# Layer 1 attention logits by one product over a block-diagonal operand, and earlier gate activations, in a fused graph network

## The edit

The row and column terms of X become one product: its stationary operand is `rows`, whose lines 0 to 23 hold the three parts of one term of each head and whose lines from 64 on are ones; its moving operand is `by_head`, 8 heads of 128 columns, whose lines 0 to 23 select the head (constant) and whose lines 64 to 87 hold the other term, spread block-diagonally by head. VectorE writes these lines for every graph (`spread_heads`), from the transposed terms, which R now puts on lines 32 to 55. In the gates, ScalarE's two activations of bank `gates_rz` wait for the products of gates r and z alone, and `hn` for its own bank; `pre` and `dd` share the memory of `hn`, and `nn` that of `tr`. The scheduler's durations follow, and the leanings have other values.

```diff
-            task("act", ("gates_u", g, c), 1074, of("pe", "gates_u", g, c, GATES - 1), of("dve", "biases"), *last)
-            task("dve", ("gates_u", g, c), 800, of("act", "gates_u", g, c, lag=LAT - 358), *last[:1])
+            task("act", ("gates_rz", g, c), 720, of("pe", "gates_u", g, c, 1), of("dve", "biases"), *last)
+            task("act", ("gates_hn", g, c), 360, of("pe", "gates_u", g, c, GATES - 1), of("act", "gates_rz", g, c, lag=0))
+            task("dve", ("gates_u", g, c), 800, of("act", "gates_hn", g, c), *last[:1])
...
+                if layer == 1:
+                    deps += [of("dve", "spread", q, u // 2)]
...
+                        task("dve", ("spread", q, k), SPREAD, me("act") if not k else of("pe", "att", q, POS[n][1, "X", 2 * k - 1], 0))
...
-        tr, tz, hn, pre, nn, dd = ([sb(f"{n}_{c}", [P, TOK]) for c in range(KC)]
-                                   for n in ("tr", "tz", "hn", "pre", "nn", "dd"))
+        tr, tz, hn = ([sb(f"{n}_{c}", [P, TOK]) for c in range(KC)] for n in ("tr", "tz", "hn"))
+        pre, nn, dd = hn, tr, hn
...
-                if gate == GATES - 1:
+                if gate:
                     last.then_inc(gates_filled[c], 1)
...
                     k, half = divmod(u, 2)
+                    pe.wait_ge(spread[s], nth(q, k, graphs=1))
                     row = rows[s][:, k, :]
                     pe.matmul(bank[:], ident_b[:], neg1[p][:, g0 + k, :].unsqueeze(1).to_broadcast([P, HU, P]),
                               start=True, stop=False, skip_group_check=True)
-                    pe.matmul(bank[:], row, sel16[:, HU * half:HU * (half + 1), :].rearrange("r a b -> r (a b)"),
-                              start=False, stop=False, skip_group_check=True)
-                    for h in range(HU):
-                        last = pe.matmul(bank[:, h * P:(h + 1) * P], sel16[:, H + HU * half + h, :], row,
-                                         start=False, stop=(h == HU - 1), skip_group_check=True)
-                    return last
+                    return pe.matmul(bank[:], row, by_head[s][:, HU * half:HU * (half + 1), :].rearrange("r a b -> r (a b)"),
+                                     start=False, stop=True, skip_group_check=True)
...
-                act.wait_ge(gates_filled[c], g + 1)
+                act.wait_ge(gates_filled[c], 2 * g + 1)
+                if g:
+                    act.wait_ge(h_ready[c], g)
                 act.activation(tr[c][:], bank3(gates_rz[c], 2)[:, 0, :], ACT.Tanh, bias=half_b[:, c:c + 1], scale=0.5)
+                act.activation(tz[c][:], bank3(gates_rz[c], 2)[:, 1, :], ACT.Tanh,
+                               bias=half_b[:, KC + c:KC + c + 1], scale=0.5).then_inc(z_ready[c], 1)
+
+            def gate_hn(g, c):
+                act.wait_ge(gates_filled[c], 2 * (g + 1))
                 act.activation(hn[c][:], bank3(gates_ih[c], 2)[:, 1, :], ACT.Identity,
                                bias=half_bh[:, 2 * KC + c:2 * KC + c + 1], scale=0.5).then_inc(r_hn_ready[c], 1)
-                if g:
-                    act.wait_ge(e_ready[c], g)
-                act.activation(tz[c][:], bank3(gates_rz[c], 2)[:, 1, :], ACT.Tanh,
-                               bias=half_b[:, KC + c:KC + c + 1], scale=0.5).then_inc(z_ready[c], 1)
...
+            def spread_heads(q, k):
+                s = STREAM[q]
+                if k:
+                    dve.wait_ge(att_filled[s], filled(q, at(q, 1, "X", 2 * k - 1)))
+                else:
+                    dve.wait_ge(*drained(q, at(q, 1, "R")))
+                side = slice(SIDE, SIDE + 3 * H)
+                dve.tensor_tensor(by_head[s][2 * SIDE:2 * SIDE + 3 * H], rows[s][side, k, :].unsqueeze(1).to_broadcast([3 * H, H, P]),
+                                  pick[side, :].unsqueeze(2).to_broadcast([3 * H, H, P]), ALU.mult).then_inc(spread[s], 1)
```

More of the change, by code:

```diff
@@ L36 @@
 SLOPE = 0.2
+SIDE = 32
 EPS = 1e-5
@@ L107 @@
 FILL = 0.9
+SPREAD = 640
 SMALL_PRODUCT = 56
@@ L110 @@
 IDENT_READY = 1600
-LEAN = [[1849060, -783638, -6515738], [2535094, -2783905, -5768258], [-313736, 67244, -2168820], [-7035160, -520822, 2302105], [3816452, -6511932, -2603951], [-5834053, 2796377, -2453728], [1243313, 702122, 2404943], [-2659354, 1428812, 2228406], [-427301, -4355595, -3233944]]
-PAIR_LEAN = [-20024, 596435, -2109744, -2212246, -7189736, 2699971, -47706, -6363526]
+LEAN = [[3505192, 1323662, 3533998], [-176409, 1823834, -687768], [-354849, 1933329, -557987], [4591622, -1682697, 4805929], [-1103892, -3418229, -3211323], [1097614, 1761322, -4730848], [1262091, 1058116, -322778], [-3160081, 297944, 968655], [-501656, 2202938, -2689880]]
+PAIR_LEAN = [-926363, -422883, -420423, -897646, -987105, 1859500, -1642307, -3186762]
 LOADS = (["wT_0", "wih_0", "wih_1", "wih_2", "xT_0", "vectors", "whh_0", "whh_1", "whh_2", "x_0", "adj_0", "xT_1", "x_1", "adj_1", "wT_1", "wT_2", "bias1"]
@@ L222, in tasks @@
                     if g:
-                        deps += [of("dve", "gates_u", g - 1, c), of("act", "gates_u", g - 1, c)]
+                        deps += [of("dve", "gates_u", g - 1, c), of("act", "gates_rz", g - 1, c)]
                         deps += [of("pe", "gates_h", g - 1, KC - 1, GATES - 1, lag=0)]
@@ L303, in tasks @@
                 deps += [att("dve", (2, "X", 0), 2)]
-            spent = {"T": cost(0, 218), "P": 748 if layer == 1 else 718, "R": cost(20, 56), "X": 690 if layer == 1 else cost(20, 168),
+            spent = {"T": cost(0, 218), "P": 748 if layer == 1 else 718, "R": cost(20, 56), "X": 450 if layer == 1 else cost(20, 168),
                      "Y": 436 if layer == 1 else cost(0, 109), "O": 660, "A": 218 if layer == 1 else cost(0, 432)}[kind]
@@ L322, in tasks @@
                 drain[b] = me("act")
+                if layer == 1:
+                    for k in range(n):
+                        task("dve", ("spread", q, k), SPREAD, me("act") if not k else of("pe", "att", q, POS[n][1, "X", 2 * k - 1], 0))
             elif kind == "X" and layer == 1:
@@ L385, in leaning @@
         return LEAN[q][CONTENT[ITEMS[q][2]][j][0] - 1]
-    if what in ("norm0", "apply0"):
+    if what in ("norm0", "apply0", "spread"):
         return LEAN[arg[0]][0]
-    if what in ("agg", "gates_h", "gates_u", "gru", "split", "turn"):
+    if what in ("agg", "gates_h", "gates_u", "gates_rz", "gates_hn", "gru", "split", "turn"):
         return PAIR_LEAN[SLOTS[arg[0]][0]]
@@ L483, in graph_layers @@
         ident_b = sb("ident_b", [P, P], BF16)
-        pick16 = sb("pick16", [6 * H, 2 * H])
+        pick = sb("pick", [P, H])
         pick2 = sb("pick2", [6, 2])
-        sel16 = sb("sel16", [P, 2 * H, P], BF16)
         sel2 = sb("sel2", [P, 2, P], BF16)
@@ L531, in graph_layers @@
         terms, rest = (per_stream(n, lambda n: [P, n, 2 * H]) for n in ("terms", "rest"))
+        by_head = per_stream("by_head", lambda n: [P, H, P], BF16)
         parts, rows = (per_stream(name, lambda n: [P, n, P], BF16) for name in ("parts", "rows"))
@@ L579, in graph_layers @@
             sems(n, NSTR) for n in ("att_filled", "xT_hi_ready", "parts_ready", "mtop_ready", "summed", "prob_ready"))
-        exp_ready, less_ready, y0_ready, added, normed, stored = (
-            sems(n, NSTR) for n in ("exp_ready", "less_ready", "y0_ready", "added", "normed", "stored"))
+        exp_ready, less_ready, spread, y0_ready, added, normed, stored = (
+            sems(n, NSTR) for n in ("exp_ready", "less_ready", "spread", "y0_ready", "added", "normed", "stored"))
         att_drained = [sems(f"att_drained_{s}", len(banks[s])) for s in range(NSTR)]
@@ L690, in _ @@
                 settle(pool.memset(parts[s][:], 0.0))
+                settle(pool.memset(rows[s][:], 1.0))
             def split_x(p):
@@ L749, in cut_terms @@
                 pool.wait_ge(*drained(q, at(q, layer, "P", n - 1)))
[L750 to L757, removed]
+                if layer == 1:
+                    sides = "p n (s h) -> p n s h"
+                    src = terms[s][:, 0:n, :].rearrange(sides, s=2)
+                    left = rest[s][:, 0:n, :].rearrange(sides, s=2)
+                    to = [parts[s][:, 0:n, 0:2 * SIDE].rearrange(sides, s=2)[:, :, :, H * a:H * (a + 1)] for a in range(3)]
+                else:
+                    src, left = h2[s][:, 0:n, D:L2C], rest[s][:, 0:n, 0:2]
+                    to = [parts[s][:, 0:n, 2 * a:2 * (a + 1)] for a in range(3)]
+                settle(pool.tensor_copy(to[0], src))
+                settle(pool.tensor_tensor(left, src, to[0], ALU.subtract))
+                settle(pool.tensor_copy(to[1], left))
+                pool.tensor_tensor(to[2], left, to[1], ALU.subtract).then_inc(parts_ready[s], 1)
             def less_one(q):
@@ L1089, in attend @@
                 if kind == "R":
-                    act.activation(flat(rows[s][:, 0:n, :]), bank[:, 0:n * P // 2].bitcast(BF16), ACT.Copy).then_inc(drained(q, j)[0], 1)
```

(20 more changed lines are left out.)

## The program it belongs to

```python
h = (x @ proj_kernel + proj_bias).reshape(b, n, H, C_HEAD)
lf = jnp.einsum('bnhc,hc->bnh', h, attn_fst)
ls = jnp.einsum('bnhc,hc->bnh', h, attn_snd)
logit = lf[:, :, None, :] + ls[:, None, :, :]
logit = jax.nn.leaky_relu(logit, negative_slope=ALPHA)
logit = jnp.where(G[..., None] == 1, logit, NEG_INF)
attn = jax.nn.softmax(logit, axis=2)
out = jnp.einsum('bijh,bjhc->bihc', attn, h)
```

```python
gi = inp @ w_ih.T + b_ih; gh = h @ w_hh.T + b_hh
r = jax.nn.sigmoid(i_r + h_r); z = jax.nn.sigmoid(i_z + h_z)
n = jnp.tanh(i_n + r * h_n)
return (1.0 - z) * n + z * h
```

## Where the time went without the edit

| | |
|---|---|
| time, median of 3 runs | 423.34 us (423.21 to 423.46) |
| the profiled execution | 423.63 us, span 421.8 us |
| TensorE busy, PE | 404.5 us (96%) x3619 |
| VectorE busy | 263.8 us (63%) |
| ScalarE busy | 272.4 us (65%) |
| GpSimd busy | 179.6 us (43%) |
| fill products (L843), 50 to 350 us | 0.37 us of PE |
| fill products (L843), 350 us to the end | 7.14 + 8.67 + 4.55 us of PE |
| X, 128-column products (L975) | 128, 219 ns each, starting 101.5 us to 373.6 us |
| idle of PE before the transposes of R (L960) | 3.2 us in 8 waits, on GpSimd's `parts` |
| granted TensorE clock, cores | 0.995 to 0.998 |

### One profiled run, no edit

How to read it: one execution, slowest core, us unless ns; L and a number is a source line. 1 busy time by engine, 2 the same in 40 slices (tenths; PEclk the granted TensorE clock), 3 DMA queues, 4 the chain that set the end, 5 groups by cost and what they waited for, 6 DMA issues and landing times.

```text
span 421.8 us, 9836 instructions; the slowest of 8 cores (419.2 to 421.8 us)
## 1 busy us (share of the span) xinstructions
PE 404.5 (96%) x3619; PEld 378.2 (90%) x3637; DVE 263.8 (63%) x676; ACT 272.4 (65%) x792; POOL 179.6 (43%) x425
## 2 busy tenths in 40 slices
PE   7999999999999999999999999999999999999993
PEld 6889999998889999999999899899999997888882
DVE  4676554458457565675655483948556576678864
ACT  2433544346896653664599765557687589998793
POOL 1022324345305753555544152474734333238575
PEclk9999999999999999999999999999999999999997
DMA  7840000022000000220000000000000000000002
GB/s 196 235 132 2 2 1 2 2 62 64 2 2 2 0 2 7 57 64 2 26 27 2 2 2 2 2 2 2 25 27 3 2 0 2 2 2 2 2 2 101
DMA packets 6815, 11.26 MB, mean 27 GB/s; under 512 B 880, under 2 KB 2288, under 8 KB 6768
## 3 DMA queue, kind: packets, MB, share of 16 engines
q1 hardware_dynamic: 6768, 10.63, 8.6%
HBM read 8.53 MB, written 2.10 MB: 25 GB/s over the span
## 4 chain that ended last, share of the span: by engine, by line
PE 69%; POOL 7%; DVE 7%; ACT 6%; DMA 5%; issue 3%; SPq 2%; POOLq 0%; DVEq 0%
PE gates_rz L785 9%; PE gates_rz L786 8%; PE gates_rz L787 8%; PE gates_ih L785 5%; PE gates_ih L787 4%; PE gates_ih L786 4%; PE node_bank L861 3%; PE att_bank L998 3%; DMA bias<-in_proj_b 3%; PE att_bank L1023 2%; PE node_bank L913 2%; PE att_bank L785 2%; PE att_bank L803 2%; PE att_bank L1006 2%; PE att_bank L975 2%
## 5 line engine op out<-in xcount | busy, mean ns | idle before, releaser
L706 POOL TENSOR_TENSOR dd<-h_feat,nn 128x256 f32<-128x256 f32 x48 | 35.9, 754 | 92.0 <-ACT nn L1071 91.9
L785 PE MATMUL gates_rz<-h_hi,whh_hi 128*128 128x256 f32 x192 | 57.9, 302 | 0.8 <-issue 0.8
L785 PE MATMUL gates_rz<-u_hi,wc_hi 128*128 128x256 f32 x192 | 57.0, 297 | 0.1
L1060 ACT ACTIVATE tr<-gates_rz,half_b 128x256 f32<-128x256 f32 x48 | 22.6, 470 | 49.6 <-PE gates_ih L787 49.2
L786 PE MATMUL gates_rz<-h_lo,whh_hi 128*128 128x256 f32 x192 | 53.7, 280 | 0.0
L787 PE MATMUL gates_rz<-h_hi,whh_lo 128*128 128x256 f32 x192 | 53.7, 280 | 0.0
L786 PE MATMUL gates_rz<-u_lo,wc_hi 128*128 128x256 f32 x192 | 53.6, 279 | 0.0
L787 PE MATMUL gates_rz<-u_hi,wc_lo 128*128 128x256 f32 x192 | 53.6, 279 | 0.0
L1100 ACT ACTIVATE prob<-prob,mtop 128x128 f32<-128x128 f32 x128 | 49.8, 399 | 2.0 <-DVE mtop L1309 1.6
L1309 DVE TENSOR_REDUCE mtop<-prob 128x4 f32<-128x512 f32 (+2 forms) x50 | 28.4, 571 | 27.4 <-ACT prob L1095 27.1
L1243 DVE SCALAR_TENSOR_TENSOR pre<-tr,hn 128x256 f32<-128x256 f32 x48 | 21.4, 446 | 37.9 <-ACT hn L1061 37.9
(11 more groups left out here) (243 smaller groups left out, 1305.8 us busy)
## 6 DMA issues: line engine op xcount, KB each, us to landing
h_feat<-in_xT SPq DMA_DIRECT2D x8, 256.0 KB, 6.0
x_in<-in_x SPq DMA_DIRECT2D x8, 256.0 KB, 6.8
out<-result SPq DMA_DIRECT2D x7, 256.0 KB, 2.0
adj_in<-in_adj SPq DMA_DIRECT2D x8, 128.0 KB, 6.6
y<-in_wT SPq DMA_DIRECT2D x2, 256.0 KB, 5.7
xn<-in_wih SPq DMA_DIRECT2D x2, 256.0 KB, 6.2
y<-in_whh SPq DMA_DIRECT2D x2, 256.0 KB, 7.2
below<-in_wih SPq DMA_DIRECT2D x1, 256.0 KB, 3.5
```

What stands on the lines that cost most here:

```text
L706: pool.tensor_tensor(dd[c][:], h_feat[r][:, c, :], nn[c][:], ALU.subtract).then_inc(d_ready[c], 1)
L785: pe.matmul(o, w_hi, x_hi, start=start, stop=False, skip_group_check=True)
L1060: act.activation(tr[c][:], bank3(gates_rz[c], 2)[:, 0, :], ACT.Tanh, bias=half_b[:, c:c + 1], scale=0.5)
```

## On the chip

The kernel now needs 1.4% more time.

The changed kernel takes 429.09 us (median of 4 runs, 428.85 to 429.52) against 423.32 us for the kernel before in the same session: a ratio of 1.0137, with a 95% interval of 1.012 to 1.0155. That is 5.8 us slower, where 5 us faster was forecast.

A forecast was written before the change was run, and what follows sets the result against it. TensorE was taken to bound the kernel from 50 to 350 us, with ScalarE busy nearly throughout after that. 423.3 - 6.0 (fewer products) + 1.0 (tail delay) = 418.3 us, range 415.5 to 421.3 us.

The forecast's parts named there:

- the 18 us of spreads: VectorE, one added operation per graph: 16 times 1.1 us, covered by gate products while TensorE bounds the kernel.
- four small products per X: TensorE, layer 1 logits: four 128-column products fewer per X, 26 x 0.23 = 6.0 us off; six in the tail bring nothing.
- one spread by 1.1 us: VectorE, 1024 columns on 24 lines: at most 1.1 us, from passes of 571 ns (512 columns) and 446 ns (256).
- the longer way to the first logits: Tail, from transposed terms to first logits: the added operation delays ScalarE, 1 us more.
- the earlier gate activations and the shared temporaries: Gates: they move waits that TensorE hardly sees, as layer 0 leaves it no idle time; counted as nothing.
- strongest way to a slower time: Tail ScalarE delayed two or three us for each of three streams, gate products stalled: 425 us; slower by over 0.2%: 0.07.

## Review

### Why the prediction was wrong

The forecast was 418.3 us (415.5 to 421.3), and the changed kernel took 429.09 us against 423.32 us. The main cause is the VectorE operation that spreads one logit term by head: 16 operations of 1.22 us, which cost about 9 us of the kernel's time (9.4 by the ratios to the kernel before, 8.9 by the medians). With them left out and all else in place the kernel took 419.84 us; with them at half their columns, 422.59 us.

Point by point:

- The prediction said that the 18 us of spreads fall on an engine with over a third of its time free and that, while TensorE bounds the kernel, the gate products cover them; it put their cost there at nothing. This is the step that failed. The same spread written where nothing reads it, with nothing of TensorE waiting for it, still gave 428.87 us, so the cost is the operation's time in VectorE's queue and not the new dependence. VectorE's idle time lies in waits for other engines between operations of a fixed order (46 us of it for ScalarE's `hn`, 15 us for GpSimd's part of the new state); behind the spread stand operations that close a gate step or feed the next products, and one that is ready while the spread runs starts up to 1.2 us late. TensorE's recorded waits ahead of the mask products of the logits are 3.2 us in the attention banks with the spread and 0.0 us without, and those ahead of the node products 2.0 and 0.9 us. These differences are about half of the cost; that the rest lies in gaps too short for the records to show is argued, not shown. The cost isn't proportional either: the first 0.68 us of each operation cost 2.8 us in all, the next 0.53 us cost 6.5 us. The scheduler had been told 0.64 us. That an order made for 1.2 us would win back the rest wasn't tried.
- The prediction took four small products per X off TensorE at 0.23 us, 26 of the 32 X in the stage that TensorE bounds, one for one: 6.0 us, and nothing in the tail, that is behind layer 0. This term was too large, and partly in the wrong place. With the order kept and no spread in either kernel, one product instead of five, with its operand's set-up, was worth 4.1 us (423.94 to 419.84 us; 4.5 us by the ratios). By the profiles only 1.9 us of it (at most some 3.6 us, allowing for the clock) came ahead of the end of layer 0, and 1.6 us behind it, where the prediction had said that a shorter product is worth nothing. Also, 23 of the 32 and not 26 start ahead of layer 0's last gate product in the kernel before.
- The prediction bounded one spread by 1.1 us. It took 1.217 us alone, and up to 1.80 us beside GpSimd: 20.1 us in all and not 18. By the Trainium skill, page VectorE: DVE Perf Modes, section on the TRN2 errata, an fp32 `tensor_tensor` addition of N columns takes (N + 151) / 0.96 ns; an estimate by it for this multiplication of a bf16 and an fp32 operand is 1224 ns for 1024 columns and 691 ns for 512. The trace agrees within 1.2%, with 1217 ns and 683 ns. The 571 ns on which the bound rests were the mean of three shapes. By shape, the trace of the kernel before has 679 ns for 512 columns and 412 ns for 256, and a straight line through the two gives 1213 ns for 1024:

```profile
L1309 DVE TENSOR_REDUCE mtop<-prob 128x4 f32<-128x512 f32 x32 | 21.6, 679 | 17.1 <-ACT prob L1095 16.9
L1309 DVE TENSOR_REDUCE mtop<-prob 128x2 f32<-128x256 f32 x14 | 5.8, 412 | 9.8 <-ACT prob L1095 9.7
```

- The prediction gave the tail 1 us for the longer way to the first logits. The sign was right and the size too small: from layer 0's last gate product to the end it was 71.5 us with the spread and 69.2 us without, 2.3 us. Against the kernel before (73.9 us) the tail got shorter, because the new order and the new gates took 3.1 us off it; they put 3.2 us ahead of it.
- The prediction counted nothing for the earlier gate activations and the shared temporaries. That was right for the temporaries: memory of their own changed 423.94 to 423.96 us. The new order and the gates together, with the old logits, cost 0.9 us.

The forecast's strongest way to a slower time put the delay in the tail's ScalarE and in gate activations that wait for the previous state. The tail's part exists, 2.3 us, though which engine carries it isn't shown; the second part doesn't show (423.94 against 423.96 us). The larger part, 6.4 us, lay ahead of the tail, where the prediction had seen no cost. By the ratios: order and gates +0.9, single product -4.5, first half of the spread +2.8, second half +6.5 us, together +5.8 us.

### What to carry to other kernels

An engine's free share is no room for new work where its queue is in order and feeds a recurrence: ask what stands behind the new operation, and who waits for that. Where a schedule is built from estimated durations, measure a new operation's duration, by its shape and not by a mean over several shapes, before the order is made; here the scheduler was told 0.64 us, an operation of 0.68 us cost 2.8 us in all, and one of 1.22 us about 9 us. To price such a term, keep the order, shorten or drop the operation alone, and compare with that kernel and not with the one before: the tail looked 2.4 us shorter against the kernel before and was 2.3 us longer for the spread; to tell its queue from its dependence, write the same operation where nobody reads it.

### What the runs showed of the hardware

A VectorE operation with two SBUF inputs held off a GpSimd operation for as long as it ran: two columns took 1.21 us beside the spread, and 0.19 us at the same place beside a maximum over the same 24x1024 elements, which takes the same 1.22 us and has one input. It goes the other way too. At 286 us, beside two GpSimd subtractions, the spread took 1.80 us and the second subtraction 1.71 us; the maximum at the same place took 1.22 us and the subtraction 0.73 us (GpSimd beside the spread, then both engines with the maximum):

```profile
286.15 0.73 POOL L725 TENSOR_TENSOR h_lo<-h_feat,h_hi 128x256 fp32r<-128x256 f32 x1
286.85 1.71 POOL L715 TENSOR_TENSOR hn<-h_feat,tr 128x256 f32<-128x256 f32 x1
```

```profile
286.17 1.22 DVE L1309 TENSOR_REDUCE by_head<-rows 24x8 bf16<-24x1024 bf16 x1
286.16 0.73 POOL L725 TENSOR_TENSOR h_lo<-h_feat,h_hi 128x256 fp32r<-128x256 f32 x1
286.85 0.73 POOL L715 TENSOR_TENSOR hn<-h_feat,tr 128x256 f32<-128x256 f32 x1
```

The Trainium skill, page SBUF — State Buffer, section Who interferes with whom, says that a VectorE instruction with two SBUF inputs contends with a GpSimd instruction that reads SBUF; the traces agree. Its price in time was about 1.25 us here (428.87 to 427.62 us, with overlapping intervals), much less than the 7.0 us that GpSimd's busy time fell by.

Products recorded as 0.28 us that start 0.12 us apart hide gaps of up to 0.16 us: TensorE's busy time fell by 0.8 us with 128 products gone, while the end of layer 0 moved 7.7 us later.
